# A three-stage graph network on one core: the third dense stage keeps its first norm out of memory, and the last edge stage scales the rows back

### Which function is being tuned?

```python
# x: 50000 x 256; 12500 edges, sorted by dst; all float32
def L0(x, src, dst, attr, bases):                       # first network
    e = gelu((x[src] + attr) @ W_pre + b_pre) * bases
    y = x + segment_sum(e, dst, 50000)
    h = relu(batchnorm(y @ W1 + b1))
    h = relu(batchnorm(h @ W2 + b2))
    return y + h
def L1(x, src, dst, rel):                               # second network
    S = x[src]
    msgs = where(rel == r, relu(relu(S @ W_r.T + b_r) @ W_r.T + b_r))   # r = 0, 1
    agg = segment_sum(msgs, dst, 50000)
    i, f, g, o = split(agg @ W_ih.T + b_ih + b_hh)
    hn = sigmoid(o) * tanh(sigmoid(i) * tanh(g))
    return relu(relu(hn @ W1.T + b1) @ W2.T + b2) @ W3.T + b3
x = layernorm(x + L0(x, ...))      # "x1"
x = layernorm(x + L1(x, ...))      # the output
```

### What was edited?

`dense3`: 2y + relu(h2) transposed is summed in PSUM by plain f32 matmuls (`twice` is 2 times the identity), row statistics are taken of two rows at a time, and u = rs * sum + base is computed straight from PSUM, with no subtraction of the first mean (it drops out of the second norm) and no x1. Only the output row is stored, 260 wide, with the root of its variance in column 256. The loops are unrolled, and relu runs six batches ahead of the final scaling.

```diff
-                    for cc in range(C):   # dense3, tensor: pN <- transpose(r)
-                        last = pe.transpose(pN[b][:, j, cc * P:(cc + 1) * P], r[:, b, cc, j * P:(j + 1) * P], K.ident[:])
+                for two in range(J // 2):
+                    pe.matmul(pN[k % 4][:, 2 * two:2 * two + 2].rearrange("p j f -> p (j f)"), twice[:],
+                              y[:, k % 4, two * 2 * F:(two + 1) * 2 * F], start=True, stop=False)
+                pe.wait_ge(relu_done, k + 1)
+                for j in range(J):
+                    for cc in range(C):
+                        last = pe.matmul(pN[k % 4][:, j, cc * P:(cc + 1) * P], r[:, k % 4, cc, j * P:(j + 1) * P], K.ident[:],
+                                         start=False, stop=j % 2 == 1 and cc == C - 1)
...
+            def pairs(out, rows):          # dense3, vector; replaces add, normed, row_stats, bn_aggr
+                for p in range(J // 2):
+                    last = dve.bn_stats(out[:, 2 * p:2 * p + 2].rearrange("p j s -> p (j s)"),
+                                        rows[:, 2 * p:2 * p + 2].rearrange("p j f -> p f j"))
+                return last
+            def first(k):
...
+                pairs(st[:, (k - 3) % 4, 0:J], pN[k % 4]).then_inc(st1_done, 1)
+            def second(k):
...
+                for j in range(J):
+                    last = dve.scalar_tensor_tensor(out=u[:, k % 3, j], in0=pN[k % 4][:, j], scalar=rs[:, (k - 3) % 4, j:j + 1],
+                                                    in1=K.base[:], op0=ALU.mult, op1=ALU.add)
+                last.then_inc(u_done, 1)
+                dve.wait_ge(u_done, k + 1)
+                pairs(st[:, (k - 1) % 4, J:2 * J], u[:, k % 3]).then_inc(st2_done, 1)
...
-                pool.tensor_tensor(out=u[:, q], in0=x1[:, q], in1=wide, op=ALU.add)      # add_base, GpSimd
-                sp.dma_start(x1_rows(x1_now)[some], x1[some, b]...)                      # store of x1
+                    pool.tensor_tensor(out=o[:, b % 4, :, F], in0=v[:, at, J:2 * J], in1=rs[:, at, J:2 * J],
+                                       op=ALU.mult).then_inc(root_kept, 1)
...
+            for k in range(6):             # dense3, scalar
+                relu(k)
+            for k in range(NB):
+                normed(k)
+                if k + 6 < NB:
+                    relu(k + 6)
```

```diff
+            def pick_src(k):               # edges1, GpSimd
...
+                    pool.indirect_dma_start(
+                        out=bounce[:, k % 2, j], out_offset=None, in_=A["out"],
+                        in_offset=bass.IndirectOffsetOnAxis(ap=K.src[:, t:t + 1], axis=0),
...
+            def move_out(k):               # edges1, sync
+                sp.wait_ge(picked[k % 2], 64 * (k // 2 - 2) + 16 * tiles(k))
+                sp.dma_start(source_rows(k), bounce[:, k % 2, 0:tiles(k)]).then_inc(moved_out[k % 2], 16)
+            def load_src(k):
...
+                sp.dma_start(xs[:, k % 4, 0:tiles(k)], source_rows(k)).then_inc(xs_full[k % 4], 16)
...
+                    for j in range(tiles(k + 2)):      # edges1, vector
+                        row = xs[:, b, j]
+                        last = dve.tensor_scalar(out=row[:, 0:F], in0=row[:, 0:F], scalar1=row[:, F:F + 1], scalar2=None,
+                                                 op0=ALU.mult)
-                    dve.tensor_tensor(out=u[:, rows], in0=pY[:, rows], in1=xd[:, (k - 1) % 2, rows], op=ALU.add)
+                    for j in range(tiles(k - 1)):
+                        row = xd[:, (k - 1) % 2, j]
+                        last = dve.scalar_tensor_tensor(out=u[:, j], in0=row[:, 0:F], scalar=row[:, F:F + 1], in1=pY[:, j],
+                                                        op0=ALU.mult, op1=ALU.add)
```

```diff
+                if SIDE <= k < SIDE + 5:   # edges0, tensor; SIDE = 6
+                    base_mlp(k - SIDE)
```

More of the change, by code:

```diff
@@ L286, in back, with base_mlp @@
                 last.then_inc(backed, 1)
+            def base_mlp(n):
+                pe.wait_ge(kept, SIDE + n)
+                pe.wait_ge(side_ready, n + 1)
+                if n == 0:
+                    pe.wait_ge(wm_full, 64)
+                    for ic in range(C):
+                        last = pe.matmul(pS[:, 0, 0:4], raw_m[:, ic], hid4[:, ic], start=ic == 0, stop=ic == C - 1)
+                elif n == 1:
+                    last = pe.matmul(pS[:, 0, 0:4], raw_m[:, M2 - M1], a1[:], start=True, stop=True)
+                elif n == 2:
+                    pe.matmul(pS[:, 0], a2[:], raw_m[:, M3 - M1:M3 - M1 + C].rearrange("p b o -> p (b o)"), start=True, stop=True)
+                    for oc in range(C):
+                        last = pe.matmul(pS[:, 1, oc * 4:(oc + 1) * 4], raw_m[:, M3 - M1 + oc], a2[:, 0:4], start=True, stop=True)
+                elif n == 3:
+                    for r in range(2):
+                        for oc in range(C):
+                            for ic in range(C):
+                                at = r * C + oc
+                                last = pe.matmul(pS[:, 0, at * 4:(at + 1) * 4], raw_rel[:, r, ic, oc * P:(oc + 1) * P],
+                                                 base4[:, ic], start=ic == 0, stop=ic == C - 1)
+                else:
+                    for r in range(2):
+                        for ic in range(C):
+                            last = pe.matmul(pS[0:4, r], b4[:, ic], raw_rel[:, r, ic], start=ic == 0, stop=ic == C - 1)
+                last.then_inc(side_product, 1)
             pe.wait_ge(consts, 1)
@@ L297, in _ @@
                 if k >= 1:
+                    if SIDE < k <= SIDE + 5:
+                        pe.wait_ge(side_ready, k - SIDE + 1)
                     back(k - 1)
[L300 to L316, removed]
+                if SIDE <= k < SIDE + 5:
+                    base_mlp(k - SIDE)
         @block.scalar
@@ new lines, in first_mlp, with second_mlp, third_mlp @@
+            def first_mlp():
+                dve.tensor_scalar(out=a1[:], in0=pS[:, 0, 0:4], scalar1=K.m_b[:, 0:1], scalar2=0.0,
+                                  op0=ALU.add, op1=ALU.max).then_inc(side_ready, 1)
+            def second_mlp():
+                dve.tensor_scalar(out=a2[:], in0=pS[:, 0, 0:1].to_broadcast([P, P]), scalar1=K.m_b[:, 1:2], scalar2=0.0,
+                                  op0=ALU.add, op1=ALU.max).then_inc(side_ready, 1)
+            def third_mlp():
+                then(dve.tensor_tensor(out=K.base[:], in0=pS[:, 0], in1=b3[:], op=ALU.add))
+                then(dve.bn_stats(base_st[:], K.base[:]))
+                then(dve.bn_aggr(base_mv[:], base_st[:]))
+                for oc in range(C):
+                    last = dve.tensor_scalar(out=base4[:, oc], in0=pS[:, 1, oc * 4:(oc + 1) * 4], scalar1=K.b3_col[:, oc:oc + 1],
+                                             scalar2=base_mv[:, 0:1], op0=ALU.add, op1=ALU.subtract)
+                last.then_inc(side_ready, 1)
@@ new lines, in shifted_biases @@
+            def shifted_biases():
+                moved = pS[:, 0, 0:2 * C * 4].rearrange("p (n o) -> p n o", o=4)[:, :, 0]
+                then(dve.tensor_tensor(out=K.minus_rel_b[:], in0=moved, in1=K.rel_b, op=ALU.subtract))
+                for r in range(2):
+                    for n in (r, r + 2):
+                        last = dve.tensor_scalar(out=b4[:, :, n], in0=K.minus_rel_b[:, r * C:(r + 1) * C], scalar1=-1.0,
+                                                 scalar2=None, op0=ALU.mult)
+                last.then_inc(side_ready, 1)
@@ new lines, in bias_rows @@
+            def bias_rows():
+                dve.memset(K.ones[:].bitcast(F32), 1.0)
+                then(dve.memset(K.rows[:].bitcast(F32), 0.0))
+                then(dve.tensor_scalar(out=keep_l[:], in0=K.part[0:4], scalar1=2.0, scalar2=None, op0=ALU.is_ge))
+                then(dve.tensor_scalar(out=keep_h[:], in0=K.part[0:4], scalar1=2.0, scalar2=None, op0=ALU.is_lt))
+                then(dve.tensor_scalar(out=odd[:], in0=keep_l[:], scalar1=-2.0, scalar2=K.part[0:4, 0:1],
+                                       op0=ALU.mult, op1=ALU.add))
+                then(dve.tensor_scalar(out=even[:], in0=odd[:], scalar1=-1.0, scalar2=1.0, op0=ALU.mult, op1=ALU.add))
+                then(dve.tensor_scalar(out=minus_even[:], in0=even[:], scalar1=-1.0, scalar2=None, op0=ALU.mult))
+                then(dve.scalar_tensor_tensor(out=rows[:, 1], in0=K.base[0:4], scalar=minus_even[:, 0:1], in1=rows[:, 1],
+                                              op0=ALU.mult, op1=ALU.add))
+                for r, mark in ((0, even), (1, odd)):
+                    then(dve.scalar_tensor_tensor(out=rows[:, 0], in0=pS[0:4, r], scalar=mark[:, 0:1],
+                                                  in1=rows[:, 0], op0=ALU.mult, op1=ALU.add))
+                then(dve.tensor_copy(rows_h.bitcast(F32R), rows))
+                then(dve.tensor_tensor(out=rows_l, in0=rows, in1=rows_h, op=ALU.subtract))
```

(160 more changed lines are left out.)

359 lines of the change are left out of this document (146 added, 213 removed).

### Where does the old version spend its time?

The page is one execution under the profiler, slowest core; times in us unless marked ns, Lnnn a source line. Parts: engine busy times, 40 slices in busy tenths (PEclk is TensorE's granted clock), DMA queues, the critical chain, the costliest instruction groups (busy, mean ns, idle before and its releaser), DMA issues. The chain is left out here.

```text
span 2247.0 us, 29418 instructions
## 1 busy us (share of the span) xinstructions
PE 1609.5 (72%) x7554; PEld 1295.5 (58%) x7554; DVE 1666.1 (74%) x3358; ACT 1365.9 (61%) x1981; POOL 1313.1 (58%) x1204
## 2 busy tenths in 40 slices
PE   2645569999996888994333333332599999999994
PEld 2434448888884655663232233232488778888884
DVE  2646646666667888996999999998377667777673
ACT  1322325555775766773888888887266656666663
POOL 5543147770006887001999999999446666666653
PEclk8877879999998999997555555555799999999997
DMA  9999759998879999995999999997412111212110
GB/s 341 368 347 352 260 161 340 342 340 316 289 249 285 342 339 342 344 325 232 385 397 399 401 404 400 395 407 308 169 37 67 63 62 57 65 63 64 55 53 32
DMA packets 171831, 572.69 MB, mean 255 GB/s; under 512 B 27441, under 2 KB 50583, under 8 KB 170322
## 3 DMA queue, kind: packets, MB, share of 16 engines
q1 hardware_dynamic: 123282, 445.99, 52.3%
q0 software_dynamic: 47136, 73.04, 13.8%
q10 hardware_dynamic: 1344, 52.84, 6.3%
HBM read 332.27 MB, written 295.04 MB: 279 GB/s over the span
## 5 line engine op out<-in xcount | busy, mean ns | idle before, releaser
L968 PE MATMUL d_pN<-k_ident,d_r 128*128 128x128 f32 x784 | 191.6, 425 | 337.2 <-ACT d_r L983 336.5
L968 PEld LDWEIGHTS d_pN<-k_ident,d_r 128*128 128x128 f32 x784 | 153.0, 222 | 375.9 <-issue 343.9
L500 DVE BATCH_NORM_STATS2 k_stats<-d_pH 128x512 f32 (+1 forms) x392 | 253.2, 688 | 100.8 <-PE d_pH L52 91.7
L991 ACT ACTIVATE d_o<-d_u,d_nb,d_rs 128x256 f32<-128x256 f32 x392 | 203.6, 590 | 81.2 <-POOL d_nb L1027 81.2
L1034 POOL TENSOR_TENSOR d_u<-d_x,k_base 128x1024 f32<-128x1024 f32 x98 | 230.9, 2356 | 14.6 <-DVE d_x L1059 9.5
L590 POOL DMA_INDIRECT scratch_y<-k_sums,k_target x98 | 151.9, 1550 | 120.7 <-POOLq L61 69.1
L50 PE MATMUL d_pH<-d_r_h,k_w_h 128*128 128x512 f32 x392 | 164.3, 419 | 57.3 <-DVE d_r_l L829 27.5
L780 ACT ACTIVATE d_r<-d_h,d_coef 128x512 f32<-128x512 f32 x196 | 149.2, 809 | 87.0 <-DVE d_r_l L829 41.8
L637 ACT ACTIVATE d_y_h<-d_pT 128x1024 fp32r<-128x1024 f32 x98 | 100.5, 1025 | 157.2 <-PE d_pT L606 133.1
L811 POOL DMA_INDIRECT scratch_y<-k_sums,k_target x98 | 175.0, 1786 | 33.3 <-issue 21.8
L530 POOL TENSOR_TENSOR bn_rstd<-bn_var,k_minus_half 128x2 f32<-128x2 f32 x2 | 1.5, 726 | 318.3 <-DMA d_h<-scratch_h 176.7
(11 more groups left out here) (201 smaller groups left out, 4960.1 us busy)
## 6 DMA issues: line engine op xcount, KB each, us to landing
d_y<-scratch_y SPq DMA_DIRECT2D x196, 512.0 KB
scratch_h<-d_h SPq DMA_DIRECT2D x196, 512.0 KB
d_h<-scratch_h SPq DMA_DIRECT2D x196, 512.0 KB
scratch_y<-in_x ACTq DMA_DIRECT2D x25, 2000.0 KB
scratch_x<-d_x SPq DMA_DIRECT2D x97, 512.0 KB
out<-d_o SPq DMA_DIRECT2D x97, 512.0 KB, 7.7
attr<-in_attr_t SPq DMA_DIRECT2D x25, 512.0 KB, 28.4
bases<-in_bases_t SPq DMA_DIRECT2D x25, 512.0 KB
```

The source lines that it names most:

```text
L500: return dve.bn_stats(out, psum)
L968: last = pe.transpose(pN[b][:, j, cc * P:(cc + 1) * P], r[:, b, cc, j * P:(j + 1) * P], K.ident[:])
L991: last = act.activation(o[:, q, j], u[:, q, j], ACT.Identity, bias=nb[:, q, J + j:J + j + 1], scale=rs[:, q, J + j:J + j + 1])
```

### What were the times without the change?

| | before |
|---|---|
| time, median of 3 | 2249.74 us |
| profiled execution | 2248.79 us, span 2247.0 us |
| PE / DVE / ACT / POOL busy | 1609.5 / 1666.1 / 1365.9 / 1313.1 us |
| DMA moved | 572.69 MB, mean 255 GB/s |
| stretch 1120 to 1180 us, inside `dense3` | DVE 57.62, POOL 54.59, ACT 50.86, PE 23.59 us of 60; 398 GB/s |
| stretch 1700 to 2200 us, inside `edges1` | PE 492.15, DVE 356.68 us of 500; 59 GB/s |

### Faster or slower?

Run time went down by 3.8%.

The kernel after took 2165.59 us (median of 4 runs, 2151.46 to 2170.66), the kernel before 2249.43 us beside it (4 runs, 2241.43 to 2251.7). The ratio is 0.9618, 95% interval 0.9592 to 0.9645: 3.8% faster. The profiled execution after took 2170.66 us, the slowest of its four, and its span is 2168.9 us.

What follows compares the result with a forecast made beforehand. It took VectorE and DMA as coinciding limits of the third dense stage and TensorE as the last stage's bound. 2250 - 95 - 13 + 8 = 2150 us, stated as 2147, 8 times in 10 between 2100 and 2192.

Steps and rivals of the forecast that it cites:

- The third dense stage: `dense3`: without x1, VectorE sets 4.3 us a batch, with transfers at 3.97 us; 421 us in all, 95 us saved.
- Four statistics: `dense3`, VectorE per batch: four row statistics of 512 stay, about 0.65 us each.
- four scalings: `dense3`, VectorE per batch: four scalings of 256 out of PSUM, 0.35 to 0.4 us each.
- TensorE taking over the addition in plain f32: `dense3`: 2048 columns a batch take 3.6 us at full clock, 7.2 at half; expected to stay near full.
- The rival: `dense3`: TensorE stays at half clock, 7.2 us a batch, total about 2435 us; any slower result was given 0.04.
- The chain for the base row: End of the first stage: this chain ran alone before the next stage's first scatter; moving it saves about 13 us.
- the price of the last stage: `edges1`, bound by TensorE: VectorE gains about 1 us a block, extra gathers fall early; 8 us charged, mostly for the start.

### Why the prediction came out 19 us low, and right in direction

The main cause of the measured gain is the third dense stage, 541.1 us before and 429.9 after. It had two limits at the same height, the work of the engines, VectorE's above all, and the transfers, and the change lowered both at once. With the dropped store replaced by another one, the stage took 555.3 us; with only the store taken from the kernel before, it took 541.5 and the whole kernel 2245.36 beside 2246.01 us. Neither alone wins anything; together they win 111 us.

Point by point:

- The third dense stage was forecast at 4.3 us a batch and 95 us less. It came to 4.09 us and 111 us less. The reason held, that VectorE would set the pace with the transfers close below: VectorE is busy 118.97 of 120 us, with the DMA engines full as well, at a share of 1.01. The size was off by 16 us on the cautious side, and its terms were not right one by one. Four statistics at 0.65 us and four scalings at 0.35 to 0.4 us make 4.0 to 4.2 us and not the 4.1 to 4.3 that were written. Each took longer, 0.69 and 0.47 us, which makes 4.65 us; the batch still takes 4.09 us, since the records of neighbouring instructions overlap, which the forecast did not count on.
- TensorE taking over the addition in plain f32 was forecast at 3.6 us a batch at the full clock, with the half clock as the way to a slower kernel. It took 3.72 us, at a granted clock of 1.00 over the stretch from 1080 to 1200 us. The price had been read where the granted clock was 0.50 (287 to 291 us of the kernel before) and halved, which held. The rival did not occur.
- The chain for the base row, moved out of the end of the first stage, was to save 13 us. The next stage starts 19.1 us earlier: the gap behind the last block went from 16.8 to 2.8 us, and the block itself ends 5 us earlier. Why it does was not looked into; in the runs that share this stage with the kernel after, ScalarE's copy of that block's sums starts at 280.7 to 285.4 us, where the two runs that have the old stage show 286.6 and 287.3.
- The step that failed is the price of the last stage, `edges1`, where source rows are now gathered early, copied to memory and loaded again: "the extra gathers fall in the first iterations. I charge 8 us, mostly for the start." The stage became 53 us longer. With each block's sources gathered straight into place and its results stored at once it was 40 us shorter than that (676.5 against 716.4 us; 38 us by the medians of the whole kernel). That the gathers come early was seen and taken for harmless; but they stand there three blocks in a row. Leaving out the copies that follow them gave 5 of 716 us, less than two executions of the same stage differ by (702.2 and 716.4 us), and fetching 16 bytes a row in place of 1,040 gave nothing further (710.8 us). Gathering one block an iteration, as many gathers in all, with results stored at once, gave 670.9 us, where leaving out the copies alone had left 711.4; 24 of these 40 us fall before the first block's product, where no store runs in either run. So the cost is the unbroken row in which GpSimd issues, above all before the first block is through, and not the number of gathers, the bytes or the copies.

The terms that were too small on the winning side, 16 and 6 us, made up for about half of what the last stage cost beyond the forecast, 53 - 8 = 45 us. That is why the total missed by 19 us only (2147 forecast, 2165.59 measured), and it is luck: errors on both sides offset each other. (The forecast's own terms add up to 2150 us; the last 3 us had no reason given.) The remaining 13 us of the last stage, of the scaling and the new start, are left unseparated.

### What carries over to other kernels?

Where two limits of a stage coincide, price a change by the one that it lowers least: here the store and the arithmetic were each worth nothing alone and 111 us together. Extra indirect transfers on an engine with idle time are not free: spread them between the waits of the others. Here one block an iteration, with results stored at once, took 40 us less in the last stage than three in a row. Where the chain of waits names no engine for tens of microseconds, compare the record of the releasing instruction with the wake-up of every engine that waits for it.

### What did the runs show of the hardware?

TensorE's results were reported late, by the records of the trace, while GpSimd issued indirect transfers in long rows, one every 1.30 us. In the kernel after, the last matmul into a buffer was recorded at 1488.57 us, and ScalarE and a DMA queue that both waited for it woke at 1501.12 and 1501.11 us. With each early gather fetching 16 bytes a row in place of 1,040 it was 20 us (1493.79 to 1514.11 us), while TensorE's record was empty and DMA moved 1 to 54 GB/s. So it is not the traffic of the data. Reports of other engines were prompt: amid the gathers of the kernel after, a scan of VectorE ended at 1503.04 us, and the copy on ScalarE that waited for it began at 1503.08. And the longer the first row of gathers, the later the first block's product: 55.6 us after the first gather with 28 in a row, 63.6 with 36, 84.4 and 88.0 with 52.

The Trainium skill, page "Perfetto Trace Analysis", section "Tensor Engine Instruction (MATMUL, LD_WEIGHTS)", says that the end of a matmul in a profile is an estimate, and that the semaphore is updated once PSUM has acknowledged the bytes. No run here shows when those matmuls truly ended; what the traces show is 12 to 20 us between the recorded matmul and the wake-up, so a backlog inside TensorE that the record does not show is not ruled out. The same skill's page "SBUF — State Buffer", section "SBUF: two separate sides", says that TensorE's port to that memory never waits for another engine. That agrees with the matmuls recorded among the gathers: in the kernel after their starts stand 0.23 us apart there (1488.11, 1488.34, 1488.57 us), and 0.23 us where GpSimd issues nothing (1536.17, 1536.40, 1536.63 us). By which path the rows of gathers hold up the wake-ups was not shown by any of the runs and stays open.
